# Two attention layers with routed experts on one core: routing moved one step earlier, work taken off GpSimd

## The chip, the cores and the metric

One core of a Trainium2 chip runs the whole program in one launch. The metric is device time in microseconds (us), median of repeated runs. The engines are TensorE (PE in the views), its weight load (PEld), VectorE (DVE), ScalarE (ACT), GpSimd (POOL) and SyncE (SP); each runs its own queue in order and waits on semaphores.

## What is computed

x has 16 x 256 tokens of 128 numbers. Four blocks follow, each with a residual: attention A, a routed expert layer, attention B, the same expert layer again.

```python
x = x + attn_a(layernorm(x))   # blocks of 64 positions, 16 heads of 8
x = x + ffn(layernorm(x))
x = x + attn_b(layernorm(x))   # position s attends over the 16 rows, torus bias
x = x + ffn(layernorm(x))

def ffn(x):                    # 8 experts, hidden 512, top 2
    logits = flat_x @ Wr
    top_vals, top_idx = top_k(logits, 2); rw = softmax(top_vals)
    h = silu(x @ Wg[e]) * (x @ Wu[e]);  eo = (h @ Wd[e]) / sqrt(12)
    out = sum over the two experts of rw * eo
```

## The kernel before, in words

The program has five stages, one block of engine programs each: a setup; `first_layer` (attention A and the routing of its tokens); an expert stage of 71 steps; `second_layer` (attention B and its routing); the expert stage again, then a sum of the outputs. A stage begins when every engine has ended the one before.

**Work unit.** 4,096 tokens are 32 tiles of 128, taken in 8 quads of 4 tiles (`QUADS`, `BATCH`) and, in the first layer, 16 pairs of 2 tiles (`PAIRS`). `first_layer` is a pipeline written out by hand: each engine runs `for p in range(-4, 2 * QUADS + 6)`, and in step p issues its share for several quads at once (`c = p // 2`). Step p of TensorE begins with `score(p + 1, 0)` (L587). TensorE's functions are `turn_x`, `project_k`, `project_q`, `project_v` (normalised input, then q, k, v), `score` (L587), `turn` (transposed probabilities), `mixing` and `flip` (attention output). VectorE's are `peak` (L710), `shift` (L717, the softmax's subtraction, which also frees the score's PSUM), and `divide` (L725, L729). Every score waits for a `shift`, and every `shift` for a score.

**Routing** of quad c, once its attention is added to `k.stream`: `residual` (L467, GpSimd, once a pair), `measure2` (mean and variance, VectorE), `root2` (four small instructions on GpSimd, L449 to L455: add eps, negate the mean, power -0.5, product), `turn_x2` and `route_logits` (TensorE, L546 and L556), `out_x2T` (ScalarE), `take` (L737, logits out of PSUM and times the root), `route` and `count` (top two, one-hot), `route_ranks` (TensorE, L568 to L574, place in the expert's list), `spot_ranks`, `weigh`, `find_places` (L774 to L784, which write `la_place`), and `dispatch(t)` (GpSimd, L479): two indirect DMAs a tile that scatter its rows to `routed` in HBM, 64 in all in a layer. `measure1` and `root1` do the same statistics for the first layernorm, and are done two quads ahead. GpSimd also adds the bias to the stream (`bias_values`, L460), and splits the experts' weights (`weight_low`, L472) in steps -1 to 7.

In step p before: TensorE does `turn_x2` and `route_ranks` at even p (of quads c-2 and c-3), `route_logits(c-2)` at odd p; VectorE `take`, `route`, `count` of quad c-2 at odd p, `spot_ranks`, `weigh`, `find_places` of quad c-3 at even p; GpSimd's scatters of quad c-3 are two tiles at even and two at odd p. Bank 7 of PSUM (`psX`) is shared in turn by k, q, v, logits and ranks, so each of them waits until the one before it is read.

**The second layer** runs one step a quad. Its GpSimd loop is, for quad c:

```python
dispatch(c * BATCH)
dispatch(c * BATCH + 1)
if c + 1 < QUADS:
    root2(c + 1)
dispatch(c * BATCH + 2)
dispatch(c * BATCH + 3)
```

and each `dispatch(t)` (L1062) waits first for `placed` (the quad's places are known) and then for a pace: q_ready, v_ready, or a number of scores done, by the tile's number in the quad. `scale_gap` (L1414) multiplies the gap of the two best logits by the root that `root2` gives; on it wait ScalarE's `rise_gap` and, behind that in ScalarE's queue, `out_back`.

After the last quad both layers add up the counts (`make_table`, L309 to L327) and write the lists' ends; the stage ends when the scatters are sent.

## Time and profile before

| | us |
|---|---|
| median of 3 runs (lowest, highest) | 874.08 (872.87, 875.25) |
| the profiled execution's own time | 876.46 |
| its span, first to last instruction | 874.2 |
| TensorE busy | 718.2 |
| VectorE busy | 504.5 |
| ScalarE busy | 480.3 |
| GpSimd busy | 364.8 |

The page gives busy time by engine over the whole span. It is an average over stages with different limits: in the span the first layer takes about 18 to 224 us, its expert stage to about 439, the second layer to about 635, the second expert stage to about 845. The views by stretch and in order of time tell which engine ends a stage.

### The profile page before, as it was taken

What the parts mean: (1) busy time and instruction counts of PE and PEld (TensorE: products, weight loads), DVE (VectorE), ACT (ScalarE), POOL (GpSimd) and SP (SyncE); (2) the same over time, 40 slices, a digit from 0 to 9 for tenths busy, and PEclk for the clock granted to TensorE, in tenths of its full rate; (3) what the DMA queues carried; (4) which work ended last, traced back from release to release, by engine and by line L of the source; (5) the groups of instructions that cost most, each with busy time, mean ns of one, the idle gap of its engine ahead of it and who ended that gap; (6) DMA issues with size and microseconds to landing.
All of it is one profiled execution on the core that took longest, in us unless ns stands there. A gap on an engine that the chain in (4) does not pass through costs nothing. (4 is left out here: it accounts for less than half of the span.)

```text
span 874.2 us, 26995 instructions
## 1 busy us (share of the span) xinstructions
PE 718.2 (82%) x8818; PEld 582.6 (67%) x8819; DVE 504.5 (58%) x1787; ACT 480.3 (55%) x968; POOL 364.8 (42%) x446
## 2 busy tenths in 40 slices
PE   1589889861699999999788899985189999999960
PEld 1256666650488888888635688874068888888850
DVE  3387887763255555565446567665335555555534
ACT  0588766530466666666326877741056666666620
POOL 1365777577133333333341115667703333333330
PEclk9999999975799999999977999997589999999995
DMA  6144011112111111111143001111211111111117
GB/s 192 40 130 115 27 48 43 39 58 81 38 48 49 46 46 49 49 46 46 34 164 127 3 5 32 39 47 46 73 36 49 46 49 49 47 46 49 46 53 260
DMA packets 53546, 54.45 MB, mean 62 GB/s; under 512 B 8192, under 2 KB 43008, under 8 KB 53472
## 3 DMA queue, kind: packets, MB, share of 16 engines
q1 hardware_dynamic: 41024, 31.61, 12.8%
q0 software_dynamic: 8640, 18.11, 6.3%
q10 hardware_dynamic: 3808, 3.70, 1.3%
q8 instruction: 53, 0.87, 0.4%
q14 instruction: 21, 0.17, 0.1%
HBM read 29.51 MB, written 23.86 MB: 61 GB/s over the span
## 5 line engine op out<-in xcount | busy, mean ns | idle before, releaser
L1641 POOL DMA_INDIRECT expert_out<-moe_b_out,moe_b_place x71 | 68.2, 960 | 145.6 <-DVE moe_b_out L1797 145.6
L1641 POOL DMA_INDIRECT expert_out<-moe_a_out,moe_a_place x71 | 68.2, 960 | 144.9 <-DVE moe_a_out L1797 144.9
L1673 PE MATMUL wide<-wgu,moe_b_hi 128*128 x284 | 94.9, 415 | 0.0
L1673 PE MATMUL wide<-wgu,moe_a_hi 128*128 x284 | 94.3, 413 | 0.2 <-DVE moe_a_lo L1769 0.2
L1062 POOL DMA_INDIRECT routed<-stream,lb_place x64 | 62.6, 977 | 39.3 <-issue 15.7
L1689 PE MATMUL wide<-wd,moe_b_hidT 128*128 x568 | 75.4, 276 | 1.6 <-issue 0.9
L1689 PE MATMUL wide<-wd,moe_a_hidT 128*128 x568 | 75.3, 276 | 1.4 <-DVE moe_a_out L1797 0.7
L479 POOL DMA_INDIRECT routed<-stream,la_place x64 | 63.0, 985 | 29.1 <-issue 16.9
L1689 PEld LDWEIGHTS wide<-wd,moe_b_hidT 128*128 128x128 f32 x568 | 69.0, 192 | 2.5 <-issue 2.5
L1689 PEld LDWEIGHTS wide<-wd,moe_a_hidT 128*128 128x128 f32 x568 | 69.0, 192 | 2.0 <-issue 2.0
L1748 ACT ACTIVATE moe_a_glow<-wide 128x512 f32<-128x512 f32 x71 | 42.5, 599 | 43.8 <-PE wide L1673 43.8
L1748 ACT ACTIVATE moe_b_glow<-wide 128x512 f32<-128x512 f32 x71 | 42.6, 600 | 43.7 <-PE wide L1673 43.5
L1809 DVE TENSOR_TENSOR moe_b_hid<-wide,moe_b_glow 128x512 f32<-128x512 f32 x71 | 49.1, 692 | 19.7 <-PE wide L1673 17.7
L1809 DVE TENSOR_TENSOR moe_a_hid<-wide,moe_a_glow 128x512 f32<-128x512 f32 x71 | 49.1, 692 | 19.6 <-PE wide L1673 16.9
L1673 PE MATMUL wide<-wgu,moe_b_lo 128*128 x142 | 56.2, 396 | 0.0
L1673 PE MATMUL wide<-wgu,moe_a_lo 128*128 x142 | 56.0, 394 | 0.0
L1673 PEld LDWEIGHTS wide<-wgu,moe_b_hi 128*128 128x128 f32 x284 | 48.5, 190 | 6.9 <-issue 0.3
L1673 PEld LDWEIGHTS wide<-wgu,moe_a_hi 128*128 128x128 f32 x284 | 48.2, 190 | 6.8 <-issue 0.7
L1755 ACT ACTIVATE moe_a_hidT<-wide 128x512 f32<-128x512 f32 x71 | 42.4, 597 | 12.7 <-PE wide L1681 12.7
L1755 ACT ACTIVATE moe_b_hidT<-wide 128x512 f32<-128x512 f32 x71 | 42.4, 597 | 12.7 <-PE wide L1681 12.7
L710 DVE TENSOR_REDUCE la_most<-wide 128x16 f32<-128x1024 f32 x32 | 38.7, 1210 | 15.5 <-PE wide L587 15.4
L1797 DVE TENSOR_SCALAR moe_a_out<-wide,moe_a_weight 128x128 f32<-128x128 f32 x71 | 24.9, 351 | 38.6 <-PE wide L1689 38.6
(280 smaller groups left out, 1683.6 us busy)
## 6 DMA issues: line engine op xcount, KB each, us to landing
moe_a_rows<-routed SPq DMA_DIRECT2D x71, 67.0 KB
moe_b_rows<-routed SPq DMA_DIRECT2D x71, 67.0 KB
lb_outs<-expert_out SPq DMA_DIRECT2D x8, 512.0 KB
la_stage<-in_wg SPq DMA_DIRECT2D x8, 256.0 KB, 2.6
la_stage<-in_wu SPq DMA_DIRECT2D x8, 256.0 KB, 3.1
wd<-in_wd SPq DMA_DIRECT2D x8, 256.0 KB, 3.6
kept<-stream SPq DMA_DIRECT2D x8, 256.0 KB, 2.7
lb_kept<-kept SPq DMA_DIRECT2D x8, 256.0 KB
```

The lines of the kernel that those rows point to most:

```text
L479: pool.indirect_dma_start(d.routed[:, :], bass.IndirectOffsetOnAxis(ap=place[:, t, j:j + 1], axis=0), k.stream[:, t, :], None).then_inc(se ...
L710: nc.vector.tensor_reduce(most[gp][:, :], psS[gp][:, :].rearrange("p (h k) -> p h k", k=BLK), X, ALU.max)\
L1062: pool.indirect_dma_start(d.routed[:, :], bass.IndirectOffsetOnAxis(ap=place[:, t, j:j + 1], axis=0), k.stream[:, t, :], None).then_inc(se ...
L1641: pool.indirect_dma_start(d.expert[:, :], bass.IndirectOffsetOnAxis(ap=place[s % 4][:, 0:1], axis=0), out[u][:, :], None).then_inc(stored[ ...
L1673: last = nc.tensor.matmul(ps[u][:, :], x[u][:, :], w(j, part), start=i == 0, stop=i == 2)
L1689: last = nc.tensor.matmul(psY[:, 0:D], hidT[u][:, c * P:(c + 1) * P], k.wd[:, bass.ds(e, 1), c, :].rearrange("p a c -> p (a c)"), start=c ...
L1748: nc.scalar.activation(glow[s % 2][:, :], psG[s % 2][:, :], ACT.Silu).then_inc(glowing.sem, 1)
L1755: nc.scalar.activation(hidT[u][:, :], psH[:, :], ACT.Copy).then_inc(crossed_copied.sem, 1)
L1797: nc.vector.tensor_scalar(out[u][:, :], psY[:, 0:D], weight[s % 4][:, 0:1], None, ALU.mult).then_inc(out_ready.sem, 1)
L1809: nc.vector.tensor_tensor(hid[u][:, :], psU[u][:, :], glow[u][:, :], ALU.mult).then_inc(hidden.sem, 1)
```

## The change

In the first layer: `residual` goes from GpSimd to VectorE; `measure1` and `root1` get buffers of their own for every quad and are issued early by the table EARLY; the routing of a quad is issued one step earlier on every engine; `take` only copies the logits, and the root is applied to the gap by a new `scale_gap`. In the second layer: of `root2` only the power stays on GpSimd, one instruction instead of four; the scatters wait for other steps, and `root2(c + 1)` stands before tile 1.

```diff
+    EARLY = {-4: (0,), -2: (1,), -1: (2, 3), 1: (4, 5), 2: (6, 7)}
...
             for p in range(-4, 2 * QUADS + 6):
                 c = p // 2
-                if 0 <= p - 2 < PAIRS:
-                    residual(p - 2)
+                for q in EARLY.get(p, ()):
+                    root1(q)
                 if p % 2 == 0:
-                    for t in range((c - 3) * BATCH, (c - 3) * BATCH + 2):
+                    for t in range((c - 3) * BATCH + 2, (c - 3) * BATCH + 4):
                         if 0 <= t < TILES:
                             dispatch(t)
-                    if 0 <= c + 2 < QUADS:
-                        root1(c + 2)
                 else:
                     if 0 <= c + 2 < QUADS:
                         bias_values(c + 2)
-                    for t in range((c - 3) * BATCH + 2, (c - 3) * BATCH + 4):
+                    for t in range((c - 2) * BATCH, (c - 2) * BATCH + 2):
                         if 0 <= t < TILES:
                             dispatch(t)
...
             def project_k(c):
                 pe.wait_ge(copied, c + 1)
-                if c >= 4:
-                    pe.wait_ge(spotted, c - 3)
+                if c >= 3:
+                    pe.wait_ge(taken, c - 2)
...
             def project_v(c):
                 if c >= 3:
-                    pe.wait_ge(taken, c - 2)
+                    pe.wait_ge(spotted, c - 2)
...
             def turn_x2(c):
                 pe.wait_ge(summed, 2 * c + 2)
-                pe.wait_ge(risen, min(8 * (c + 2) + 3, 4 * PAIRS))
+                pe.wait_ge(risen, min(4 * (2 * c + 3) + 1, 4 * PAIRS))
...
             for p in range(-3, 2 * QUADS + 3):          # TensorE
-                if even and 0 <= c - 3 < QUADS:
-                    route_ranks(c - 3)
-                if not even and 0 <= c - 2 < QUADS:
-                    route_logits(c - 2)
...
                     flip(p - 1)
+                if not even and 0 <= c - 1 < QUADS:
+                    turn_x2(c - 1)
...
                     turn(p, 1, 1)
                 if even and 0 <= c - 2 < QUADS:
-                    turn_x2(c - 2)
+                    route_ranks(c - 2)
                 if not even and 0 <= c + 2 < QUADS:
                     turn_x(c + 2)
+                if not even and 0 <= c - 1 < QUADS:
+                    route_logits(c - 1)
...
             for p in range(-4, 2 * QUADS + 4):          # VectorE
                 if 0 <= p - 2 < PAIRS:
                     divide(p - 2)
-                if even and 0 <= c - 3 < QUADS:
-                    spot_ranks(c - 3)
+                    residual(p - 2)
+                if not even and 0 <= c - 2 < QUADS:
+                    scale_gap(c - 2)
                 if here:
                     peak(p, 1)
                     shift(p, 1)
-                if even and 0 <= c - 3 < QUADS:
-                    weigh(c - 3)
-                    find_places(c - 3)
-                if even and 0 <= c + 2 < QUADS:
-                    measure1(c + 2)
                 if not even and 0 <= c - 2 < QUADS:
+                    spot_ranks(c - 2)
+                    weigh(c - 2)
+                    find_places(c - 2)
+                if even and 0 <= c - 2 < QUADS:
                     take(c - 2)
                     route(c - 2)
                     count(c - 2)
...
             def root2(c):                               # second layer, GpSimd
                 pool.wait_ge(moments2, c + 1)
-                nc.gpsimd.tensor_scalar(root_in2[u][:, 0, :], mom2[u][:, :, 1], EPS, None, ALU.add)
-                nc.gpsimd.tensor_scalar(root_in2[u][:, 1, :], mom2[u][:, :, 0], -1.0, None, ALU.mult).then_inc(part_rooted2, 1)
...
+                nc.gpsimd.tensor_tensor(k.stream[:, c * BATCH:(c + 1) * BATCH, D + 4], root_in2[u][:, :],
+                                        k.const[:, C_ROOT:C_TOKEN].to_broadcast([P, BATCH]), ALU.pow).then_inc(rooted2, 1)
             def dispatch(t):
                 if t % BATCH == 0:
                     pool.wait_ge(placed, c + 1)
-                pace, count = ((q_ready, min(c + 6, QUADS)), (v_ready, min(c + 5, QUADS)),
-                               (scored, min(2 * c + 11, 2 * QUADS)), (scored, min(2 * c + 12, 2 * QUADS)))[t % BATCH]
-                pool.wait_ge(pace, count)
+                elif t % BATCH < 3:
+                    pace, count = ((q_ready, min(c + 6, QUADS)), (v_ready, min(c + 5, QUADS)))[t % BATCH - 1]
+                    pool.wait_ge(pace, count)
+                else:
+                    pool.wait_ge(scored, min(2 * c + 11, 2 * QUADS))
...
                     dispatch(c * BATCH)
-                    dispatch(c * BATCH + 1)
                     if c + 1 < QUADS:
                         root2(c + 1)
+                    dispatch(c * BATCH + 1)
```

The second layer's VectorE gets the rest of `root2`: one `tensor_scalar` at the end of `measure2`, one `scalar_tensor_tensor` in `scale_gap`.

GpSimd's queue in the first layer, in steps 12 and 13 (`la_placed` is the semaphore that says the places are known; here it stands for quad 3). Before:

```order
L467 TENSOR_TENSOR stream<-la_mix0,stream 128x2x128 [waits la_divided,la_based]
L479 DMA routed<-stream,la_place 34688x134 [waits la_placed]
L479 DMA routed<-stream,la_place 34688x134 x3
L467 TENSOR_TENSOR stream<-la_mix1,stream 128x2x128 [waits la_divided,la_based]
L479 DMA routed<-stream,la_place 34688x134 x4
```

Now:

```order
L472 DMA routed<-stream,la_place 34688x134 x4
L472 DMA routed<-stream,la_place 34688x134 [waits la_placed]
L472 DMA routed<-stream,la_place 34688x134 x3
L448 TENSOR_SCALAR la_root_in21<-la_mom21 128x4 [waits la_moments2]
L449 TENSOR_SCALAR la_root_in21<-la_mom21 128x4
```

The residuals are gone from the queue, and the wait for the places, now for quad 4, has moved to the odd step; behind it stands the next quad's root.

TensorE's queue in the first layer, from the end of an odd step to the k projection of the next even one (L514, L523 before; L505, L547, L514 now: input turned, logits, k projected; L578 now is the score). Before:

```order
L514 MATMUL wide<-const,la_norm 128x128 [waits la_risen,la_normed]
L514 MATMUL wide<-const,la_norm 128x128 x3
L587 MATMUL wide<-la_kz,la_qT 64x256 [waits la_shifted]
L587 MATMUL wide<-la_kz,la_qT 64x256 x7
L568 MATMUL wide<-region,ones 128x32 [waits la_v_out,la_picked]
...
L623 MATMUL wide<-la_probT,la_stand 18x64 [waits la_divided,la_v_out,la_risen]
L623 MATMUL wide<-la_probT,la_stand 18x64 x31
L523 MATMUL wide<-la_xT,wqk_a 128x512 [waits la_spotted,la_copied]
```

Now:

```order
L505 MATMUL wide<-const,la_norm 128x128 [waits la_risen,la_normed]
L505 MATMUL wide<-const,la_norm 128x128 x3
L547 MATMUL wide<-wr,la_x2T 128x8 [waits la_v_out,la_copied2]
L547 MATMUL wide<-wr,la_x2T 128x8 x3
L578 MATMUL wide<-la_kz,la_qT 64x256 [waits la_shifted]
L578 MATMUL wide<-la_kz,la_qT 64x256 x7
L614 MATMUL wide<-la_probT,la_stand 18x64 [waits la_divided,la_v_out,la_risen]
L614 MATMUL wide<-la_probT,la_stand 18x64 x31
L514 MATMUL wide<-la_xT,wqk_a 128x512 [waits la_taken,la_copied]
```

The logits now end the odd step, and the k projection waits for VectorE's `take` of those logits (which VectorE issues behind the even step's second `shift`) instead of for `spot_ranks`.

## Rows read from the trace of the kernel before

**Rows 1.** By stretch: busy PE, PEld, DVE, ACT, POOL; granted clock; DMA share; GB/s.
```profile
110.00:189.00 79.00, 68.62 (x1165) 49.72 (x1163) 63.34 (x201) 43.90 (x83) 53.80 (x74) 0.92 0.15 46
505.00:575.00 70.00, 68.77 (x2120) 57.06 (x2120) 49.74 (x191) 50.47 (x93) 33.11 (x45) 1.00 0.09 28
...
178.00:224.00 46.00, 14.03 (x207) 12.02 (x207) 20.54 (x113) 6.07 (x13) 35.28 (x42) 0.60 0.22 71
577.00:635.00 58.00, 27.14 (x405) 23.12 (x405) 27.09 (x152) 11.02 (x22) 43.97 (x54) 0.67 0.18 56
```

**Rows 2.** GpSimd in order of time, end of first layer (start, duration, then what).
```profile
188.75 0.68 POOL L467 TENSOR_TENSOR stream<-la_mix,stream 128x256 f32<-128x256 f32 x1
189.60 1.09 POOL L479 DMA_INDIRECT routed<-stream,la_place  x1 [0.17 <-issue]
...
199.19 0.96 POOL L479 DMA_INDIRECT routed<-stream,la_place  x1 [0.30 <-issue]
...
202.32 1.09 POOL L479 DMA_INDIRECT routed<-stream,la_place  x1 [0.16 <-issue]
...
221.52 0.96 POOL L479 DMA_INDIRECT routed<-stream,la_place  x1 [0.30 <-issue]
```

**Rows 3.** VectorE in order of time, steps 13 to 18 of the first layer.
```profile
165.39 0.19 DVE L737 TENSOR_TENSOR la_logit<-wide,stream 128x32 f32<-128x32 f32 x1 [3.35 <-PE wide L556]
...
180.21 1.23 DVE L717 TENSOR_TENSOR la_prob<-wide,la_most 128x1024 f32<-128x1024 f32 x1
...
185.29 0.21 DVE L774 TENSOR_TENSOR la_spot<-la_hot,wide 128x64 f32<-128x64 f32 x1
...
186.13 0.22 DVE L784 TENSOR_REDUCE la_place<-la_spot 128x8 uint32<-128x64 f32 x1
...
202.26 0.19 DVE L737 TENSOR_TENSOR la_logit<-wide,stream 128x32 f32<-128x32 f32 x1 [4.82 <-POOL stream L455]
```

**Rows 4.** TensorE in order of time, first layer (idle before and what ended it).
```profile
161.67 0.63 PE L546 MATMUL wide<-const,stream 128*128 128x128 f32 x4 [0.48 <-ACT la_probT L882]
...
164.29 1.06 PE L556 MATMUL wide<-wr,la_x2T 128*128 128x8 f32 x8
...
171.11 1.09 PE L587 MATMUL wide<-la_kz,la_qT 32*64 32x256 f32 x16 [1.12 <-DVE la_prob L717]
...
175.16 1.09 PE L587 MATMUL wide<-la_kz,la_qT 32*64 32x256 f32 x16 [0.67 <-DVE la_prob L717]
```

**Rows 5.** Durations on VectorE: `divide`'s product; a sum of two SBUF tiles.
```profile
L729 DVE TENSOR_TENSOR la_mix<-wide,la_inv 128x256 f32<-128x256 f32 x16 | 6.8, 425 | 0.6
```
```profile
L1312 DVE TENSOR_TENSOR stream<-lb_kept,lb_outs 128x512 f32<-128x512 f32 x8 | 5.5, 692 | 8.0 <-DMA lb_outs<-expert_out 8.0
```

**Rows 6.** GpSimd in order of time, end of the second layer.
```profile
577.49 0.96 POOL L1062 DMA_INDIRECT routed<-stream,lb_place  x1 [1.42 <-PE wide L1119]
...
604.04 0.24 POOL L1045 TENSOR_SCALAR lb_root_in<-lb_mom 128x4 f32<-128x4 f32 x1
...
604.65 1.05 POOL L1048 TENSOR_TENSOR stream<-lb_root_in,const 128x4 f32<-128x4 f32 x1
...
632.37 0.96 POOL L1062 DMA_INDIRECT routed<-stream,lb_place  x1 [0.30 <-issue]
```

**Rows 7.** VectorE in order of time, end of the second layer.
```profile
583.48 0.21 DVE L1431 TENSOR_REDUCE lb_place<-lb_spot 128x8 uint32<-128x64 f32 x1
...
586.63 0.38 DVE L1339 BATCH_NORM_AGGREGATE lb_mom<-lb_stats 128x2 f32<-128x6 f32 x4
...
618.14 0.17 DVE L1414 TENSOR_TENSOR lb_less<-lb_less,stream 128x4 f32<-128x4 f32 x1 [2.52 <-POOL stream L1051]
```

**Rows 8.** One stretch of the first layer at the lower clock, by engine.
```profile
132.10:135.80 3.70, 3.70 (x76) 2.58 (x73) 3.21 (x8) 0.60 (x1) 1.64 (x3) 0.54 0.02 4
```

**Rows 9.** GpSimd's bias sum, and VectorE's gap beside it, in order of time.
```profile
124.92 1.19 POOL L460 TENSOR_TENSOR stream<-stream,rows 128x512 f32<-128x512 f32 x1 [1.12 <-ACT la_norm L836]
```
```profile
125.30 0.84 DVE L747 TENSOR_TENSOR la_less<-la_top 128x4 f32<-128x4 f32 x1
```

More of the change, by code:

```diff
@@ L360, in first_layer @@
         two = lambda name, shape, dt=F32: [sb(f"{name}{u}", shape, dt) for u in range(2)]
-        stats, mom, root_in, rstd, nmr = (two(x, s) for x, s in (
+        each = lambda name, shape: [sb(f"{name}{c}", shape) for c in range(QUADS)]
+        stats, mom, root_in, rstd, nmr = (each(x, s) for x, s in (
             ("stats", [P, BATCH, 6]), ("mom", [P, BATCH, 2]), ("root_in", [P, 2, BATCH]), ("rstd", [P, BATCH]), ("nmr", [P, BATCH])))
@@ L461, in bias_values @@
                     .then_inc(based, 1)
-            def residual(p):
-                pool.wait_ge(based, p // 2 + 1)
-                pool.wait_ge(divided, p + 1)
-                tile = k.stream[:, 2 * p:2 * p + 2, 0:D]
-                nc.gpsimd.tensor_tensor(tile, mix[p % 2][:, :, :], tile, ALU.add).then_inc(summed, 1)
             def weight_low(s):
@@ L603, in turn @@
                         pe.wait_ge(copied, min(c + 2, QUADS))
-                    elif c >= 2:
-                        pe.wait_ge(copied2, c - 1)
+                if gp == 1 and w == 0 and p % 2 and p >= 3:
+                    pe.wait_ge(copied2, p // 2)
                 for i in range(4):
@@ L634, in flip @@
                 last.then_inc(flipped, 1)
-            for p in range(-3, 2 * QUADS + 6):
+            for p in range(-3, 2 * QUADS + 3):
                 c = p // 2
@@ L730, in divide, with residual, scale_gap @@
                                         inverse.unsqueeze(3).to_broadcast([P, 16, 2, HD]), ALU.mult).then_inc(divided, 1)
+            def residual(p):
+                dve.wait_ge(based, p // 2 + 1)
+                dve.wait_ge(divided, p + 1)
+                tile = k.stream[:, 2 * p:2 * p + 2, 0:D]
+                nc.vector.tensor_tensor(tile, mix[p % 2][:, :, :], tile, ALU.add).then_inc(summed, 1)
             def take(c):
                 dve.wait_ge(logits, c + 1)
+                nc.vector.tensor_copy(logit[:, :, :], psX[:, 0:BATCH * EXPERTS].rearrange("p (t e) -> p t e", e=EXPERTS))\
+                    .then_inc(taken, 1)
+            def scale_gap(c):
+                u = c % 2
                 dve.wait_ge(rooted2, c + 1)
-                scale = k.stream[:, c * BATCH:(c + 1) * BATCH, D + 4:D + 5]
-                nc.vector.tensor_tensor(logit[:, :, :], psX[:, 0:BATCH * EXPERTS].rearrange("p (t e) -> p t e", e=EXPERTS),
-                                        scale.to_broadcast([P, BATCH, EXPERTS]), ALU.mult).then_inc(taken, 1)
+                dve.wait_ge(gap, c + 1)
+                nc.vector.tensor_tensor(less[u][:, :], less[u][:, :], k.stream[:, c * BATCH:(c + 1) * BATCH, D + 4], ALU.mult)\
+                    .then_inc(gap_scaled, 1)
             def route(c):
@@ L796, in weigh @@
                     .then_inc(weighed, 1)
-            for p in range(-4, 2 * QUADS + 6):
+            for p in range(-4, 2 * QUADS + 4):
                 c = p // 2
@@ L820, in _ @@
                     count(c - 2)
+                for q in EARLY.get(p, ()):
+                    measure1(q)
                 if not even and 0 <= c - 1 < QUADS:
@@ L836, in normalise1 @@
                     last = nc.scalar.activation(norm[:, t, :], k.stream[:, c * BATCH + t, 0:D], ACT.Identity,
-                                                bias=nmr[u][:, t:t + 1], scale=rstd[u][:, t:t + 1])
+                                                bias=nmr[c][:, t:t + 1], scale=rstd[c][:, t:t + 1])
                 last.then_inc(normed, 1)
@@ L890, in rise_gap @@
             def rise_gap(c):
-                act.wait_ge(gap, c + 1)
+                act.wait_ge(gap_scaled, c + 1)
                 nc.scalar.activation(rise[c % 2][:, :], less[c % 2][:, :], ACT.Exp).then_inc(risen2, 1)
@@ L898, in _ @@
             act.wait_ge(cleared, 2)
-            for p in range(-4, 2 * QUADS + 6):
+            for p in range(-4, 2 * QUADS + 4):
                 c = p // 2
@@ L902, in _ @@
                 here, behind = 0 <= p < PAIRS, 0 <= p - 1 < PAIRS
+                if not even and 0 <= c - 2 < QUADS:
+                    rise_gap(c - 2)
                 if not even and 0 <= c + 2 < QUADS:
                     normalise1(c + 2)
-                if even and 0 <= c - 3 < QUADS:
-                    rise_gap(c - 3)
                 if 0 <= p + 1 < EXPERTS:
@@ L916, in _ @@
                     rise_up(p, 0, 1)
+                if not even and 0 <= c - 1 < QUADS:
+                    out_x2T(c - 1)
                 if even and 0 <= c + 1 < QUADS:
@@ L923, in _ @@
                     rise_up(p, 1, 1)
-                if even and 0 <= c - 2 < QUADS:
-                    out_x2T(c - 2)
                 if not even and 0 <= c + 2 < QUADS:
```

53 lines of the change are left out of this document (22 added, 31 removed).

## The prediction, before the changed kernel was run

> **What bounds the kernel now.** I read the engines' busy time by stretch first. In both attention stages TensorE is the busy one while attention lasts: 68.6 of 79.0 us in the first layer, 68.8 of 70.0 in the second [rows 1]. At the end of either stage that turns: from 178 to 224 us GpSimd is busy for 35.3 of 46.0 us and TensorE for 14.0, from 577 to 635 us GpSimd for 44.0 of 58.0 and TensorE for 27.1 [rows 1]. The busy share understates GpSimd there. In order of time its scatters follow each other with 0.30 us of "issue" between them, so a scatter holds the queue for 0.96 + 0.30 = 1.27 us, and no wait on another engine is seen from 176 to the last scatter, which ends at 221.52 + 0.96 = 222.48 [rows 2]. In the second layer it is the same from 577.49, where a scatter waits for TensorE for the last time, to 632.37 + 0.96 = 633.33 [rows 6]. The other engines wait for GpSimd instead: VectorE 4.82 us for a root at 202.26 [rows 3], 2.52 us at 618.14 [rows 7]. So each attention stage ends when GpSimd has worked off its queue. What counts is when the scatters begin to run without a gap, and what else stands between them.
>
> **First layer: what leaves the tail.** A residual in GpSimd's queue takes 189.60 - 188.75 = 0.85 us there [rows 2]; the 16 go to VectorE. A root takes 202.32 - 199.19 - 1.27 = 1.9 us, and the scatter behind it 0.13 us more, 2.0 together [rows 2]; it stays in this layer. More weighs that the routing comes a step earlier. The places of quad 5 are there at 186.13 + 0.22 = 186.35 in step 16 [rows 3]. In the new order `find_places` follows in step 15, right behind the last softmax subtraction, which ends at 180.21 + 1.23 = 181.44 [rows 3]. Ahead of them stand, new on VectorE, a residual and the scaling of the gap. No row has the residual: it is bounded by 0.35 us (half of the 0.69 us sum of twice its width, two SBUF tiles) and by that 0.69 itself, and I take 0.43, the duration of `divide`'s product of the same size [rows 5]. The scaling is 0.17 as in the second layer [rows 7]. Five small instructions up to the places took 186.35 - 185.29 = 1.06 [rows 3]. So with the pace of attention unchanged quad 5 is placed at 181.44 + 0.60 + 1.06 = 183.1.
>
> **Does the pace change?** Two kinds of wait go. `turn_x2` waited 0.48 us for ScalarE, as at 161.67, five times up to there [rows 4]; in its new place the exponential that it waits for is a group older, so 2.4 us go. TensorE waited 1.12 and 0.67 us for `shift` at 171.11 and 175.16 [rows 4], after VectorE had stood 3.35 us at `take`, waiting for logits [rows 3]; now the logits end the step before. That is 1.8 us. Against it, logits (1.06 us [rows 4]), ranks (0.1) and a residual (0.43) of one more quad stand ahead of that point: 1.6. Net gain 2.4 + 1.8 - 1.6 = 2.6, so the places of quad 5 come at 180.5. The early `measure1`/`root1` bursts fall into steps 1 and 2; I cost them at nothing, since they only take the place of the ones in steps 0, 2 and 4, and TensorE's next need of VectorE comes over 2 us later. They also put four roots, 8 us, ahead of `weight_low` in steps 1 and 2; the weights' staging buffers come free some 3 us later, which the wait of two steps until ScalarE wants them hides. If that cover were gone it would cost those 3 us once.
>
> From 180.5 the queue runs without a gap: quads 5, 6 and 7 are 24 x 1.27 - 0.30 = 30.1 us, two roots 4.0. The end is 214.6 against 222.48: **7.9 us gained**. Quads 6 and 7 must be placed in time for that. Quad 6 needs GpSimd's root of step 15, which stands behind four scatters (180.5 + 5.1 + 2.0 = 187.6), and its scatters are due at 192.7; quad 7 is due at 204.8 and is placed about 202. Bounds: 5.3 if the pace gain does not come, 13.0 with the clock (below). The counts' table (5.3 us of VectorE behind the last places) still ends before the scatters.
>
> **Second layer.** Until 577.49 scatters wait for paces, so shorter roots gain nothing there. At 577.49 `v_ready` of quad 7 releases quad 3's tile 2 instead of its tile 1; four scatters end at 582.5, and then quad 4's must wait for its places at 583.48 + 0.21 = 583.69 [rows 7], which hang on TensorE, not on GpSimd. From there 32 scatters are 40.5 - 0.3 = 40.2 us. A root falls from 2.0 to 1.1: what goes is the stretch from 604.04 to 604.65 [rows 6] and about as much at the end for the product and its wait. Three roots are 3.3. The root of quad 5 waits: its variance is ready at 586.63 + 0.38 + 0.29 (the eps sum moved to VectorE) = 587.3 [rows 7], GpSimd is there at 586.4: 0.9. End: 583.75 + 40.2 + 3.3 + 0.9 = 628.1 against 633.33: **5.2 us gained**. Quads 5 to 7 are placed in time because VectorE's waits for GpSimd (2.52 at 618.14 [rows 7]) shrink. Bounds: 3 if the two added VectorE instructions and the changed release delay quad 4's places by 2 us, 7 if its places come earlier and only the work counts. Up to 575 us TensorE is busy 68.8 of 70.0 and VectorE 49.7 [rows 1]; eight times 0.45 us more of VectorE hides beside that.
>
> **Sum.** 7.9 + 5.2 = 13.1. The profiled execution took 876.46 us, so 863.4; the median of the runs shown is 2.4 lower, 874.08, so **861.0**. The expert stages are untouched. A measurement of this kernel can tell about 0.3%, 2.6 us, from no change.
>
> **A rule against the sum.** GpSimd's bias sum ran from 124.92 to 126.11, and VectorE's gap subtraction, from two SBUF tiles, began at 125.30 and took 0.84 us, until 126.14 [rows 9]; the same form took 0.17 elsewhere [rows 7]. The residual now on VectorE reads two SBUF tiles as well, 16 times, in the steps in which GpSimd adds the bias. The Trainium skill ("SBUF — State Buffer", section on SBUF's two separate sides) says that VectorE with two SBUF inputs and a GpSimd operation that reads SBUF share an exclusive lock, and that the loser is blocked for the other's whole instruction. By that rule, the trace agrees. Worked out from the rows, a block costs up to 1.2 us; about four residuals after routing has begun can meet a bias sum (steps 5 to 11), so at most 4.8 us of VectorE. VectorE has 63.3 us of work in 79.0 [rows 1], so I take nothing in the sum and keep 4.8 for a rival.
>
> **Rivals.**
> - *VectorE eats the pace gain.* The residuals and their blocks come before the second `peak`; TensorE then waits for `shift` where it waited for ScalarE. For it: the waits of 1.12 and 0.67 us [rows 4] show how near VectorE is. Against: it loses a `measure1` of 1.2 us a quad. The 2.6 us go, and up to 4.8 more: gain 13.1 - 2.6 = 10.5 down to 5.7, that is 863.6 to 868.4.
> - *The low clock goes too.* Three stretches of 3.7 us between 110 and 160 run at a granted clock of 0.54, the lower level of 1.2 GHz, after TensorE stood idle and then ran the small rank products (the second is in [rows 8]). The ranks now stand elsewhere and less idle time precedes. If all three vanish, 3 x 3.7 x 0.46 = 5.1 us more: 855.9. They may as well reappear behind the logits, so they are not in the sum.
> - *Slower.* `project_k` is now behind `take` in five even steps (4 to 12). If VectorE arrives late, its `divide` (0.8), residual, `peak`, `shift` and `take` take 0.8 + 0.43 + 1.23 + 1.23 + 0.2 = 3.9 us after the step's start, while TensorE comes to `project_k` after 2.1: it stands 1.8 us. If each such stand also brings the low clock (3.7 x 0.46 = 1.7) that is 3.5 a step, 17.5 in five, less the 13.1 gained: about **878**. It decides from stalls of 13.1 / 5 = 2.6 us a step on. Against it: TensorE waited for `shift` only behind VectorE's stand of 3.35 us at `take` [rows 3, 4], which the new order takes away.
> - *The end is not GpSimd's issue.* If what ends the stage is the scatters' landing or a memory queue, moving them gains nothing: 874. Against: TensorE starts again at 225.0, 2.5 us after the last issue, and DMA is busy 0.22 of that stretch [rows 1].
>
> **How the numbers follow.** The forecast, within 858.5 and 864: 0.62. Low clock gone: 0.13. VectorE eats the gain: 0.17. Slower: 0.04. No effect: 0.04. The range of 8 in 10 takes in most of the second and third case: 855.5 to 867. Faster by over 0.3% holds for the first three, 0.92; within 0.3% 0.04; slower 0.04.
>
> **What would show it.** The last scatter of the first layer ends near 214.6 and that of the second about 13 us earlier than 633.3. GpSimd's tail holds no residual, and its last wait for `la_place` is near 180. TensorE's `turn_x2` has no wait for ScalarE, and its wait for `take` at `project_k` is under 0.5 us. Each root of the second layer is one instruction of 1.05 us. The prediction is wrong if GpSimd waits for places later than 183, if TensorE waits over 1 us at `project_k`, or if the expert stages change their length.

## The result, and the profile after

| kernel | median, us (lowest, highest, runs) | ratio to before |
|---|---|---|
| before | 874.55 (867.87, 884.73, 20) | |
| changed | 863.04 (856.23, 872.38, 20) | 0.9861 [0.9839, 0.9882] |
| changed again (e5) | 860.12 (856.08, 865.79, 6) | 0.9835 [0.9789, 0.9880] |
| changed, third time (e12) | 860.40 (851.99, 863.69, 6) | 0.9846 [0.9795, 0.9898] |

The kernel before was run again beside each of the last two (873.04 and 872.26 us). The ratios, here and below with a 95% interval in brackets, are of fast runs alone (without the three of the changed kernel's 20 that are over 1.5% above its fastest), so they differ a little from those of the medians printed. Predicted were 861.0 us, 0.985 of the time before: 13.1 us gained; the ratio 0.9861 is 12.2 us of 874.55. The single runs spread over some 16 us, so two profiles differ by more than the kernels do: the profiled execution of the changed kernel has a span of 855.5 us, 18.7 less than the one of before. From the page of the changed kernel, the line of busy times:

```profile
PE 705.7 (82%) x8818; PEld 576.1 (67%) x8819; DVE 517.4 (60%) x1827; ACT 479.4 (56%) x968; POOL 346.9 (41%) x406
```

GpSimd has 40 instructions and 18 us less, VectorE 40 instructions and 13 us more, as the diff says. Busy time by stretch, in the same four stretches as [rows 1]:

```profile
110.00:189.00 79.00, 69.89 (x1213) 52.07 (x1207) 69.03 (x226) 47.06 (x88) 46.99 (x60) 0.94 0.16 51
505.00:575.00 70.00, 65.17 (x1938) 54.21 (x1939) 48.58 (x197) 45.19 (x84) 37.16 (x38) 1.00 0.12 37
178.00:224.00 46.00, 15.50 (x146) 11.09 (x145) 19.72 (x104) 9.37 (x21) 26.71 (x32) 0.63 0.21 63
577.00:635.00 58.00, 30.15 (x286) 23.12 (x287) 26.76 (x146) 14.47 (x32) 31.88 (x33) 0.71 0.19 57
```

In the first of them VectorE (the third pair of numbers) is now as busy as TensorE, 69.0 beside 69.9 us; that margin matters below. The last two tell less than they did, since the stages end inside them. GpSimd in order of time at the end of the first layer, beside [rows 2]:

```profile
180.21 0.96 POOL L472 DMA_INDIRECT routed<-stream,la_place  x1 [4.47 <-DVE la_place L783]
...
185.03 0.24 POOL L448 TENSOR_SCALAR la_root_in<-la_mom 128x4 f32<-128x4 f32 x1
...
197.14 0.24 POOL L448 TENSOR_SCALAR la_root_in<-la_mom 128x4 f32<-128x4 f32 x1
...
213.28 0.96 POOL L472 DMA_INDIRECT routed<-stream,la_place  x1 [0.30 <-issue]
```

The last wait for places ends at 180.21 and the last scatter at 214.24; predicted were 180.5 and 214.6. Between them stand two roots, 24 scatters and no residual. VectorE in the step that ends with these places, beside [rows 3]:

```profile
176.09 0.43 DVE L724 TENSOR_TENSOR stream<-la_mix,stream 128x256 f32<-128x256 f32 x1
...
177.76 1.22 DVE L705 TENSOR_TENSOR la_prob<-wide,la_most 128x1024 f32<-128x1024 f32 x1
178.90 0.21 DVE L773 TENSOR_TENSOR la_spot<-la_hot,wide 128x64 f32<-128x64 f32 x1
...
179.73 0.21 DVE L783 TENSOR_REDUCE la_place<-la_spot 128x8 uint32<-128x64 f32 x1
```

The residual took 0.43 us, as taken; from the end of the last subtraction (178.98) to the places (179.94) are 0.96 us. And GpSimd at the end of the second layer, beside [rows 6]:

```profile
566.28 0.96 POOL L1058 DMA_INDIRECT routed<-stream,lb_place  x1 [2.04 <-PE wide L1115]
...
571.72 0.95 POOL L1058 DMA_INDIRECT routed<-stream,lb_place  x1 [0.69 <-DVE lb_place L1431]
...
575.25 1.04 POOL L1044 TENSOR_TENSOR stream<-lb_root_in,const 128x4 f32<-128x4 f32 x1 [1.32 <-DVE lb_root_in L1338]
...
615.64 0.96 POOL L1058 DMA_INDIRECT routed<-stream,lb_place  x1 [0.30 <-issue]
```

The root is one instruction of 1.04 us, the queue waits once more for quad 4's places and once for the eps sum, and the last scatter ends at 616.60. From the last wait for a pace to there are 50.3 us; predicted 50.6, before 55.84.

### The profile page after: what moved, and what is told of

It reads as the page before. It is cut to its first block and busy times, and to the rows that moved or that the text cites. A ratio compares the mean times of both kernels' runs of the same rounds, so it can differ in the third digit from the quotient of the medians.

```text
span 855.5 us, 26975 instructions
## 1 busy us (share of the span) xinstructions
PE 705.7 (82%) x8818; PEld 576.1 (67%) x8819; DVE 517.4 (60%) x1827; ACT 479.4 (56%) x968; POOL 346.9 (41%) x406
## 3 DMA queue, kind: packets, MB, share of 16 engines
q1 hardware_dynamic: 41024, 31.61, 13.1%
## 5 line engine op out<-in xcount | busy, mean ns | idle before, releaser
L1797 DVE TENSOR_SCALAR moe_b_out<-wide,moe_b_weight 128x128 f32<-128x128 f32 x71 | 24.9, 351 | 39.1 <-PE wide L1689 39.1
```

Of the source, the lines that this page charges most:

```text
L1797: nc.vector.tensor_scalar(out[u][:, :], psY[:, 0:D], weight[s % 4][:, 0:1], None, ALU.mult).then_inc(out_ready.sem, 1)
```

## Why single profiles mislead here

Two profiles of the same changed kernel, from TensorE's restart after the first layer's routing to a point near the end of the expert stage, and from there to the first places of the second layer. The instructions are the same. First the changed kernel, then the same in e5, another run of it:

```profile
216.79:428.00 211.21, 205.59 (x1358) 180.29 (x1358) 117.86 (x426) 132.32 (x286) 67.98 (x71) 0.98 0.17 45
428.00:509.48 81.48, 67.95 (x1703) 45.29 (x1704) 49.45 (x150) 52.85 (x97) 19.47 (x35) 0.97 0.23 80
```

```profile
214.64:426.00 211.36, 205.80 (x1358) 180.27 (x1358) 117.78 (x426) 132.37 (x286) 67.62 (x71) 0.99 0.16 45
426.00:516.87 90.87, 79.23 (x1703) 52.02 (x1704) 49.64 (x150) 53.20 (x97) 19.30 (x35) 0.81 0.25 72
```

The expert stage agrees to 0.15 us. The second stretch has the same 1703 matmuls and takes 81.48 us at a granted clock of 0.97 and 90.87 at 0.81: 9.4 us, with the clock as the one difference that these rows show. From the first layer's last scatter to quad 0's places in the second layer the 14 profiles of this document have 294.3 to 304.8 us, whatever their code (before 300.4, changed 295.2). The second layer's last scatter ended 16.7 us earlier (616.60 beside 633.33) where about 13 were predicted; 5.1 of the 16.7 come from that stretch. So I read each layer for itself, over all profiles: the end of the first layer's last scatter, and in the second layer the time from quad 0's places to the end of the last scatter.

## The experiments

"New" is the changed kernel's code, "old" that of before. The runs e1 to e4, e5 to e8 and e9 to e12 were made on one chip each.

| run | layer 1 | layer 2 | median, us | ratio | last scatter, layer 1 | layer 2, places 0 to last scatter |
|---|---|---|---|---|---|---|
| before | old | old | 874.55 | | 222.48 | 110.50 |
| changed | new | new | 863.04 | 0.9861 | 214.24 | 107.12 |
| e1 | new | old | 859.34 | 0.9847 [0.9807, 0.9886] | 208.70 | 110.56 |
| e2 | old | new | 869.05 | 0.9941 [0.9913, 0.9969] | 222.57 | 109.18 |
| e3 | new | new root, old releases | 856.58 | 0.9812 [0.9775, 0.9850] | 210.11 | 107.30 |
| e4 | new | old root, new releases | 864.25 | 0.9880 [0.9843, 0.9917] | 211.07 | 111.00 |
| e5 | new | new | 860.12 | 0.9835 [0.9789, 0.9880] | 212.11 | 108.48 |
| e6 | old order, residual on VectorE | new | 867.82 | 0.9928 [0.9891, 0.9965] | 218.68 | 108.96 |
| e7 | new order, residual on GpSimd | new | 859.16 | 0.9826 [0.9789, 0.9863] | 210.63 | 106.70 |
| e8 | new, one-instruction root | as e3 | 860.17 | 0.9852 [0.9814, 0.9890] | 211.18 | 107.09 |
| e9 | new | new root, no releases | 860.41 | 0.9860 [0.9818, 0.9902] | 210.79 | 108.25 |
| e10 | new, residual twice | new | 863.66 | 0.9907 [0.9877, 0.9936] | 217.82 | 106.85 |
| e11 | new | as e3 | 859.10 | 0.9854 [0.9808, 0.9900] | 214.07 | 107.83 |
| e12 | new | new | 860.40 | 0.9846 [0.9795, 0.9898] | 214.51 | 108.50 |

### One layer alone: e1, e2

The changed first layer in front of the second layer of before, and the reverse; neither needs an edit of its own.

> The first layer as changed, the second as before. Theory (each layer's stage ends with GpSimd's queue, and the gains add): 7.9 to 8.2 us below the kernel before, ratio about 0.991, with the last scatter of the first layer near 214 us and the stretch from the second layer's start to its last scatter as before. Rival (part of the first layer's gain is run-to-run change of the clock): under 5 us.

> The first layer as before, the second as changed. Theory: 3.4 us (what the stretch from step 508 us to the last scatter lost in the changed kernel) to 5.2 us (prediction) below the kernel before, ratio 0.994 to 0.996. Rival (added VectorE work or the new releases slow attention in the second layer): under 2 us, and the attention iterations are longer than 15.1 to 15.9 us.

e1 gained more than the theory gave: 874 x 0.0153 = 13.4 us, its last scatter at 208.70. The rival of e1 falls. e2 gained 874 x 0.0059 = 5.2 us by the ratio and 1.3 by the stage in its profile; its attention steps were indeed longer (quad 0's places to quad 1's 16.53 us beside 15.55 before), which is what the rival said. The two gains add up to 18.6 us, where both together gave 12.2 to 14.4 in three measurements. The intervals of e1 and e2, some 3.4 and 2.4 us to either side, leave little room for the 6.4 us to the first of these; that stays open. And e1's ratio, 0.9847, is that of the changed kernel (0.9835 to 0.9861): whole times do not show that the second layer's change adds anything to the first's. That it gains rests on e2 and on the stage.

To see where the first layer's gain sits, TensorE's step of a quad is read from one transposition of `turn_x` to the next. Four such steps in the first layer as before (in e2), busy times by engine and then the granted clock:

```profile
72.69:91.14 18.45, 16.50 (x285) 11.63 (x285) 12.28 (x44) 14.62 (x28) 8.97 (x15) 1.00 0.45 130
91.14:109.86 18.72, 16.78 (x291) 11.85 (x291) 16.01 (x52) 13.79 (x27) 14.11 (x17) 1.00 0.10 32
109.86:130.54 20.68, 18.31 (x290) 12.88 (x291) 17.35 (x53) 12.79 (x25) 15.72 (x22) 0.92 0.16 48
130.54:150.90 20.36, 18.41 (x291) 12.89 (x291) 16.56 (x54) 12.89 (x25) 14.29 (x20) 0.92 0.14 45
```

and in the changed first layer (e1, then e12):

```profile
72.98:90.95 17.97, 16.52 (x290) 11.92 (x291) 17.05 (x47) 14.70 (x29) 7.46 (x7) 1.00 0.47 140
90.95:108.93 17.98, 16.52 (x291) 11.93 (x291) 17.22 (x44) 13.82 (x27) 14.89 (x17) 1.00 0.14 43
108.93:128.35 19.42, 18.14 (x291) 12.86 (x291) 17.82 (x52) 12.78 (x25) 11.73 (x15) 0.91 0.16 48
128.35:146.32 17.97, 16.51 (x290) 11.92 (x291) 15.95 (x48) 12.78 (x25) 10.73 (x14) 1.00 0.14 47
```

```profile
72.99:92.51 19.52, 18.07 (x290) 12.88 (x291) 17.30 (x48) 14.70 (x29) 7.45 (x7) 0.91 0.45 130
92.51:112.97 20.46, 18.21 (x290) 12.86 (x291) 18.38 (x45) 13.78 (x27) 15.04 (x17) 0.92 0.12 38
112.97:132.57 19.60, 18.14 (x291) 12.85 (x291) 17.79 (x51) 12.79 (x25) 11.61 (x14) 0.91 0.15 47
132.57:150.54 17.97, 16.52 (x290) 11.92 (x291) 15.77 (x48) 12.78 (x25) 10.72 (x14) 1.00 0.15 48
```

At full clock the step from 73 us fell from 18.45 to 17.97 and the next from 18.72 to 17.98. Of that 0.48 are the wait of `turn_x2` for ScalarE, as predicted. In the old order the third of these steps also holds a wait of the score for `shift`, in e2 as in the kernel before (0.44 us at 110.71), and the prediction's sum left it out:

```profile
110.91 1.09 PE L587 MATMUL wide<-la_kz,la_qT 32*64 32x256 f32 x16 [0.43 <-DVE la_prob L717]
```

A step that holds a stretch at the lower level (1.2 GHz) is some 1.6 us longer in either order: 20.36, and 20.68 less this wait, beside 18.72; 19.42 to 19.60 beside 17.97. How many there are changes from run to run: up to the last `peak`, three in both profiles of the old order with the residual on GpSimd, one in e6; in the eight of the changed first layer one (e1), two (e3, e4, e9), the length of three (changed, e5, e11), four (e12), on average 2.5. The last scatter follows that count: 208.70 with one, 210.1 to 211.1 with two, 212.1 to 214.2 with three, 214.51 with four. (In the changed kernel's own profile a score at 41.69 us still takes 1.98 us, not the 1.09 that it takes in e1 at 40.94; its step that ends at 58.40 is 1.8 us longer than e1's.) The mean of the eight is 211.95, 10.6 us before 222.5.

### The parts of the first layer: e6, e7

e6 keeps the order of before and only moves the sum:

```diff
                 if 0 <= p - 2 < PAIRS:
                     divide(p - 2)
+                    residual(p - 2)
...
-                if 0 <= p - 2 < PAIRS:
-                    residual(p - 2)
```

(the lines taken out are those of GpSimd). e7 is the changed kernel with the reverse of that: `residual` back at the head of GpSimd's step.

> First layer in the order of before with only the 16 residual sums moved from GpSimd to VectorE; second layer as changed. Theory: three residuals of 0.85 us leave the tail behind quad 4's places, so the last scatter of the first layer ends 2 to 3 us before 222.5, near 220; no waits at turn_x2 go. In all 5 to 8 us below the kernel before with the second layer's share of 3 to 5. Rival (relief is most of the first layer's gain): last scatter before 216.

> The changed kernel with the residual sums back on GpSimd, at the head of its step. Theory: quad c's sums now stand behind a quad's scatters and are needed a step earlier, so TensorE waits at turn_x2 for GpSimd, 1 to 3 us a quad; the first layer loses the larger part of its gain, last scatter at 214 to 222. Rival (only the tail's three residuals count): 2.6 us slower than the changed kernel, last scatter near 211 to 213.

e6: last scatter at 218.68, 3.8 us earlier than before, of them some 2.9 behind quad 5's places (33.25 us from these to the end beside 36.13); the rival falls. The theory gave 2 to 3. But e6 has one stretch at the low clock up to the last `peak` where before and e2 have three. At 1.6 us each that is 3.2 us, and quad 5's places came only 0.9 earlier: its steps are otherwise over 2 us longer. TensorE waits there for `shift` 0.91 us at 111.7 (0.44 at 110.7 before) and 0.32 at 151.0 (none before), so the sum costs VectorE time in the old order. By the ratio e6 is 1.1 us ahead of e2, which differs from it in the place of the sum alone, and that is within the intervals; its whole gain of 6.3 us is in the 5 to 8 expected.

e7 went against my expectation. Its steps are 17.97 to 18.02 us at full clock, `turn_x2` waits for no residual, and its last scatter ends at 210.63. This is GpSimd's queue in e7's tail, the sums between the rows already known:

```profile
182.10 0.68 POOL L466 TENSOR_TENSOR stream<-la_mix,stream 128x256 f32<-128x256 f32 x1
187.84 0.69 POOL L466 TENSOR_TENSOR stream<-la_mix,stream 128x256 f32<-128x256 f32 x1
...
209.68 0.95 POOL L478 DMA_INDIRECT routed<-stream,la_place  x1 [0.31 <-issue]
```

Only two sums stand there, and from the places' release (175.36) to the end are 35.3 us where the changed kernel has 34.0: the relief takes 1.3 us off the tail once the routing is earlier. Nothing shows that it takes them off the whole: quad 5's places came at 175.08 in e7 and at 176.4 on average in e3, e4 and e9, which have two stretches at the low clock too, and these end at 210.1 to 211.1 beside 210.63. The median says the same (859.16 beside e5's 860.12). Up to quad 5 GpSimd waits for places (2.87 us at 159.31 and again at 175.36 in e7), so a sum of 0.85 fits in. The step earlier is the change; that moving the sum gains anything beside it is not shown. e7 keeps the other parts of the first layer's change, the table EARLY, its buffers and the new `scale_gap`; what these are worth by themselves was not tried.

### What the moved sum costs VectorE: e10

```diff
+                nc.vector.tensor_tensor(spare[:, :, :], mix[p % 2][:, :, :], tile, ALU.add)
                 nc.vector.tensor_tensor(tile, mix[p % 2][:, :, :], tile, ALU.add).then_inc(summed, 1)
```

> The changed kernel with each residual sum done twice on VectorE (the first into a buffer that nobody reads): the suspected cost of the moved sums, 0.43 us each, doubled. VectorE waited 4.4 us for TensorE before 6 reciprocals between 110 and 165 us, 0.7 each. Theory (the sums hide in that wait): first-layer steps stay 17.97 us, the time stays within 1.5 us of the changed kernel. Rival (VectorE paces the first layer): each pair of sums adds 0.86 us to a step, 5 to 7 us slower.

It lies between the two: 3.3 us slower than e12 on the same chip by the median, 5.3 by the ratio (0.9907 beside 0.9846), where 16 x 0.43 = 6.9 us were added. At full clock the steps stay near 18 us (17.98 in one), so there most of it hides; but the last scatter ends at 217.82, there are four stretches at the low clock up to the last `peak`, and TensorE waits 1.09 and 1.19 us for `shift`. The margin is thin, and one event uses it up. It is in e8, e11 and e12 too. The sum of pair 4 in e12 on VectorE, the instruction beside it on GpSimd, and TensorE afterwards, each in order of time:

```profile
102.09 3.07 DVE L724 TENSOR_TENSOR stream<-la_mix,stream 128x256 f32<-128x256 f32 x1
```

```profile
102.36 2.52 POOL L465 TENSOR_TENSOR wgu<-la_stage,wgu 128x512 fp32r<-128x512 f32 x2
```

```profile
107.69 1.09 PE L578 MATMUL wide<-la_kz,la_qT 32*64 32x256 f32 x16 [0.80 <-DVE la_prob L705]
```

and the same two in e1:

```profile
99.34 0.43 DVE L724 TENSOR_TENSOR stream<-la_mix,stream 128x256 f32<-128x256 f32 x1
```

```profile
100.83 2.52 POOL L465 TENSOR_TENSOR wgu<-la_stage,wgu 128x512 fp32r<-128x512 f32 x2
```

In e12 the sum meets the two `weight_low` subtractions (until 104.88) and ends at 105.16, 2.64 us late; TensorE then waits 0.80 us for `shift`, and that step is 20.46 us beside 19.52 and 19.60 for its neighbours at the same granted clock. In e1 `weight_low` starts a microsecond after the sum has ended; there it is a small instruction of `weigh` that is held (2.23 us at 102.28), and TensorE waits for nothing. In e8 the same meeting costs most, the sum and then TensorE:

```profile
101.39 3.16 DVE L720 TENSOR_TENSOR stream<-la_mix,stream 128x256 f32<-128x256 f32 x1
```

```profile
107.15 1.09 PE L572 MATMUL wide<-la_kz,la_qT 32*64 32x256 f32 x16 [1.52 <-DVE la_prob L701]
```

So the collision is a matter of how the two queues stand to each other. All four profiles with it had a stretch at the low clock before 98 us. Of the other profiles with the sum on VectorE and the new order only the changed kernel's had one, at 77, and it has no collision: such a stretch may bring it about, but need not. The Trainium skill ("SBUF — State Buffer", section on its two separate sides) has the rule that I set against the sum: whichever of the two engines starts first keeps the shared lock for its whole instruction, and the other waits. The trace agrees that the sum is held while GpSimd works. It does not bear out the rest: the sum was held over two instructions, and it is the one whose recorded start came first. I had looked for it beside the bias sum, 1.2 us at most, and not beside `weight_low`.

### The parts of the second layer: e3, e4, e9, e11

e3 and e11 are one kernel, with the dispatch of before; e4 has the root of before:

```diff
-                elif t % BATCH < 3:
-                    pace, count = ((q_ready, min(c + 6, QUADS)), (v_ready, min(c + 5, QUADS)))[t % BATCH - 1]
-                    pool.wait_ge(pace, count)
-                else:
-                    pool.wait_ge(scored, min(2 * c + 11, 2 * QUADS))
+                pace, count = ((q_ready, min(c + 6, QUADS)), (v_ready, min(c + 5, QUADS)),
+                               (scored, min(2 * c + 11, 2 * QUADS)), (scored, min(2 * c + 12, 2 * QUADS)))[t % BATCH]
+                pool.wait_ge(pace, count)
```

> The changed kernel with the one-instruction root, but the second layer's scatters released by the steps of before. Theory: the last wait for a pace then holds back tiles 1 to 3 of quad 3 in place of tiles 2 and 3, so that after it one more tile (2.5 us) and the root stand ahead of quad 4, whose places are there by then: 2 to 3 us slower than the changed kernel, that is 864.9 to 865.9 beside 863. Rival (places of quad 4 and 5 bind either way): within 1 us of the changed kernel.

> The changed kernel with the new releases, but the four-instruction root of before in the second layer. Theory: three roots in the tail are 0.9 us longer each, less the wait of 1.3 us for the eps sum at the root of quad 5, which partly hides it: 1.4 to 2.7 us slower than the changed kernel. Rival (the roots' length hides behind waits for places): within 1 us.

> e3's kernel once more, beside the changed kernel on one chip: the changed kernel with the releases of before. Theory (new releases cost TensorE 1.1 us of steps and let the second low stretch of the clock double, and return 0.3 us in the tail): 1 to 3 us faster than the changed kernel, about 858. Rival (what e3 gained was the chip's day): within 0.7 us.

e3 was not slower but, at 856.58 us, the fastest of all. That did not come back: beside the changed kernel on one chip e11 has 0.9854 and e12 0.9846, while by the median e11 is 1.3 us faster. So neither e11's theory nor its rival is decided, and whole times cannot part the two releases. The stage can, within its spread. From quad 0's places to the last scatter: old root and old releases 110.50 and 110.56; new root alone 107.30, 107.09, 107.83 (e3, e8, e11), mean 107.4; new releases alone 111.00 (e4, by the ratio 1.7 to 3.9 us slower than the changed kernel's three, where its theory gave 1.4 to 2.7); both 106.70 to 109.18 in seven profiles, mean 108.0. So the root gives 3.1 us. The releases give nothing; the 0.5 us lost with either root is less than the spread of seven profiles (2.5 us) and is not shown by these sums alone. A shorter stretch shows it. From quad 0's places to quad 3's, at full clock in all 14 profiles, the five with the old releases take 46.6 to 47.4 us, mean 46.8, and the nine with new ones or none 47.4 to 48.6, mean 48.0: 1.2 us. Behind quad 4's places some 0.4 come back (45.4 in e3, e8 and e11, 44.9 with both).

Where the root's 3.1 are: in e3 the last wait for a pace ends at 560.36 and the last scatter at 612.28, 51.92 us; before it were 55.84. The difference of 3.92 is four roots at 0.98 (those of quads 4 to 7; I had counted the three behind quad 4's places). Some 0.7 of it are lost again, since that wait itself ends 55.4 us after quad 0's places and not 54.7. On that way TensorE stands with no semaphore to wait for twice, 0.70 and 1.33 us, where it stood 0.45 and 0.91 before. Where the releases lose: the step from quad 0's places to quad 1's takes 15.08 to 15.55 us in the five profiles with the old releases and 16.0 to 16.5 in all nine with the new ones or with none. TensorE in order of time in the changed kernel, the V projection:

```profile
516.34 1.55 PE L1115 MATMUL wide<-wv_b,lb_xT 128*32 128x32 f32 x106
518.62 0.39 PE L1115 MATMUL wide<-wv_b,lb_xT 128*32 128x32 f32 x22 [0.73 <-issue]
```

and the same one in e11:

```profile
515.11 1.52 PE L1113 MATMUL wide<-wv_b,lb_xT 128*32 128x32 f32 x128
```

In the changed kernel the 128 small matmuls stop after 106 for 0.73 us with no semaphore to wait for; with the old releases they run through. This stand is in this V projection in all nine profiles with new or no releases (0.43 to 0.97 us) and in none of the five with the old ones; a later one, in the last V projection, is in both.

The views name nothing that stops TensorE there, but the trace's DMA packets say more. Every stand in these two projections, 23 in all, begins at the same matmul (after 106 of 128 in the first, after 119 in the last) and ends 1.3 to 1.5 us after a packet of 16,384 bytes of the queue `instruction` has ended, whether it lasts 0.43 or 1.90 us: in the changed kernel that packet runs from 515.98 to 517.26 and TensorE goes on at 518.62. The other stands without a releaser in the second layer's attention, from 0.4 us up, end 1.2 to 1.6 us after such a packet. With the old releases it has ended 0.9 to 1.3 us before the first of the two projections starts, with the new ones or none it ends 0.5 to 1.1 us after that. The plain reading is that TensorE waits for its next instructions; it rests on the times alone, since the trace does not say whose the packet is. That its moment hangs on where GpSimd's scatters lie is shown by the comparison; what makes it later is not.

e9 takes the releases away altogether:

```diff
-                elif t % BATCH < 3:
-                    pace, count = ((q_ready, min(c + 6, QUADS)), (v_ready, min(c + 5, QUADS)))[t % BATCH - 1]
-                    pool.wait_ge(pace, count)
-                else:
-                    pool.wait_ge(scored, min(2 * c + 11, 2 * QUADS))
```

> The changed kernel with no release but the places in the second layer: a quad's eight scatters follow each other as soon as it is placed. In six profiles with the new releases TensorE stands 0.4 to 1.0 us with no releaser inside the fifth project_v and 1.2 to 1.9 in the last one; in four with the old releases it does not in the first and 0.9 to 1.45 in the last. Theory (scatters beside project_v delay TensorE's stream of instructions, and a release only chooses where they fall): the attention steps grow by 0.5 us or more each, quad 0's places to quad 4's take over 63.5 us beside 61.9, while the tail is no shorter than 44.8; 2 to 6 us slower than the changed kernel. Rival (the stands belong to TensorE's program alone): the same steps as the changed kernel, within 1 us of it.

My theory fell: e9 is as fast as e12 (860.41 and 860.40), its stage 108.25 us is that of the changed kernel, and so is its first step, 16.01. New releases do what no releases do. That does not make its rival right, by which the stands belong to TensorE's program alone: with the old releases the same program runs through.

### A candidate, and the control: e8, e5, e12

e8 has the old releases and gives the first layer the one-instruction root too, with the eps sum behind `measure2` and the product in `scale_gap`, as the second layer has them.

> A version that may beat both: the changed kernel with the old releases of the second layer (as in e3) and the one-instruction root in the first layer too. Theory: two roots in the first layer's tail become 0.9 us shorter each, 1.8 us below e3 (856.6): about 854.8, 19 us below the kernel before. Rival (VectorE's two more small instructions delay quad 5's places): no gain on e3.

Its tail shortened as expected: 32.1 us from the release of quad 5's places (179.10) to the last scatter (211.18) beside 34.0. But these places came 1.2 us later than the mean of the changed first layer (178.82 beside 177.67), within its spread, and the median is 860.17. Its profile holds the collision with `weight_low`, 1.52 us of TensorE's time, so one profile does not tell what the two added instructions cost. No version was shown to beat the changed kernel.

> The changed kernel itself, beside the others on one chip. With the first layer alone 14.7 us were gained and with the old releases 17.4, against 11.5 of the changed kernel on another chip. Theory (the new releases of the second layer cost about 3 us): 11 to 13 us below the kernel before. Rival (chip and clock differ from run to run, the releases cost nothing): 15 to 18 us below.

> The changed kernel on the same chip, the partner of e9 to e11. Both theories: 860 to 863 us, ratio 0.984 to 0.986, first-layer steps of 17.97 at full clock.

e5 at 0.9835 (14.4 us of 873) lies between its two cases, e12 at 0.9846 in its range. Over the three measurements the changed kernel stands at 0.984 to 0.986.

## Right and wrong, step by step

The time was right to 2 us, and that is luck: two errors of opposite sign, 2.7 us too little in the first layer and 2.7 too much in the second. Read from the changed kernel's own three profiles (changed, e5, e12) the layers gained 8.9 and 2.5 us.

- **The queue rule** (a stage ends when GpSimd has worked off its scatters) held. From the release of quad 5's places to the last scatter predicted 34.1 us, measured 34.0 in the changed kernel and in e1; e8's two shorter roots took 1.9 off that stretch.
- **First layer, predicted 7.9, measured 10.6** on average over eight profiles (8.0 to 13.8). The places of quad 5 came at 177.67 on average (174.42 to 180.23) and not at 180.5. Of the 2.85 us some 0.9 are the clock: three stretches of 1.6 before (4.8 us), 2.5 of 1.55 now (3.9). The other 2 are pace, and the term that was mis-sized is the charge of 1.6 us for the extra logits, ranks and residual ahead of that point. At full clock only the step that ends near 73 us is longer, by 0.45 us (16.90 beside 16.45, in the eight profiles and in before and e2), and it holds one `turn_x2` more and no new wait. With it goes the wait for `shift` at 110.71, 0.44, that I had overlooked. This is an estimate by difference from single profiles. The terms of 0.48 a quad and 0.43 for the residual were right. The early bursts cost nothing, as taken, and the 3 us of `weight_low` did not come: the step from 40 to 56 us takes 15.9 in e1, e3, e4, e5, e9 and e12 as before; in the changed kernel and e11, where it is 17.8 and 16.4, it begins with a score that takes 2.0 and 1.6 us and not 1.09. The small instructions up to the places are six, not five; their 1.06 us was read rightly.
- **The low clock goes too** (0.13) did not happen: it stayed, at the same price a stretch, and its number varies from run to run (one to four; in the old order three, three, and one in e6, so that it became rarer is not shown). I had treated as one case of all or nothing what is a spread.
- **VectorE eats the pace gain** (0.17) happened in single executions through a block of 2.6 to 2.7 us at one sum (e8, e10, e11, e12), and there cost 0.8 to 1.5 us of TensorE's time, not the 2.6 to 7.4 of the rival. My bound of 1.2 us for a block was the wrong neighbour's.
- **Second layer, predicted 5.2, measured 2.5** (110.53 less 108.0). The tail was right: from quad 4's places to the end 44.8 to 45.2 us in all seven profiles of the new second layer, predicted 44.4, before 49.6. The step that failed is "quad 4's places come when they came": the way there from quad 0's places grew from 60.9 to 61.9 us (changed, e7, e10: 61.9 to 62.0), and to 63.4 to 64.3 where the low clock came in (e2, e5, e6, e12). The gain is a little under my lower bound of 3. What I had booked at nothing is what the releases do to TensorE: 1.2 us up to quad 3's places. It shows as only 1.0 at quad 4's, because in before and e1 the step from quad 3 to quad 4 holds a stretch at the low clock (granted 0.88) and in changed, e7 and e10 it does not. Whether the low clock comes in oftener through the releases stays open: that step has 0.88 or 0.89 in all five profiles with the old ones, and 1.00 in three, 0.89 in two and 0.78 or 0.79 in four of the others. I also gave the releases part of the tail's gain; the root does nearly all of it (45.4 in e3, e8 and e11).
- **Slower** and **the end is not GpSimd's issue** did not occur: `project_k` has no wait for `take` in the changed kernel or e1 and one of 0.3 us in e4, e5 and e8, and TensorE restarts at 216.79, 2.6 us after the last scatter, as before.

## What to carry to other kernels

Where one queue works off a backlog at the end, start the backlog earlier: moving the routing a step forward gave the first layer's gain with the relief or without it; relieving the queue alone gave 3.8 us at the last scatter of one profile, and 1.1 by the ratio. Count every item that stands between the last real wait and the end, also those of the previous group. And when runs of one kernel spread wider than the change is worth, compare the stage that the change touches over several profiles, and do not judge a variant by one good median.

## What the runs showed of the hardware

- An addition of two SBUF tiles on VectorE, 0.43 us by itself, took 3.07 beside two GpSimd subtractions of 2.52 us together: it was held over both, though its recorded start was 0.27 us before the first of them.
- The same instructions of one kernel took 81.5 or 90.9 us in two executions, with a granted clock of 0.97 and 0.81, in the stretch where TensorE starts again after the expert stage.
- Where GpSimd's scatters start beside a run of 128 small matmuls decided whether TensorE stood 0.4 to 1.0 us in it without a semaphore to wait for. All 23 stands of this kind ended 1.3 to 1.5 us after a 16,384-byte packet of the instruction queue.
